# A fused decoder layer on one core: three centrings change engine, and the orders of loads, matmuls and vector work are remade

### Which function is being tuned?

```python
x = x + attn(layernorm(x))      # 16 heads of 16; rotary on q and k; decaying linear attention in
                                # chunks of 128 tokens: (q k^T * decay) v + (q * decay) state;
                                # then rms_norm(.) * rms_w, then @ Wo
x = x + xattn(layernorm(x))     # kv = ctx @ W_k.T + b_k;  sim = (p @ kv) @ kv.T / 16
                                # softmax(layernorm(sim) * ln_gamma + ln_beta) over 256 columns
x = x + ffn(layernorm(x))       # top 2 of 8 experts; sum over e of gate_e * (x @ We[e] + be[e])
```

### What was edited?

The computation stays the same. (1) The subtraction of the mean from the inputs of sequences 1 to 3 goes from GpSimd to ScalarE as an activation with a bias, for which VectorE now writes the negated mean. (2) On GpSimd, the centring `x1_centre` and the scaling `w_o_scale` become one 128x512 operation with a broadcast operand each, where each was two 128x256 operations with a scalar per partition. (3) The two negations of gamma and beta go from GpSimd to ScalarE. (4) The context load moves from the ScalarE queue to the sync queue behind the three projection weights, `x[1]` and `x[2]` come earlier, and `w_r` comes last of the weights. (5) TensorE's idle matmuls at the start (`keep_clock`) go from 10 calls to 5. (6) The order of the calls on all engines is remade: all sixteen decay products come earlier than before among the expert units, sequences 2 and 3 go through their second block side by side, and the four expert products of tile (0, 0) come late.

```diff
+        nmean = two("nmean", [P, TILES])
             load_x(0)
             for n in range(3):
                 load_w(n)
+            sp.dma_start(cin[:]..., ctx...).then_inc(s_ctx, 16)
+            load_x(1)
             sp.dma_start(cst[:, C_COS:], consts[:, C_COS:]).then_inc(s_cst, 16)
-            load_x(1)
+            load_x(2)
             for t in range(TILES):
                 sp.dma_start(b_ctx[t * DC:(t + 1) * DC], b_k.rearrange("(p a) -> p a", a=1)).then_inc(s_bx, 16)
             sp.dma_start(dec[:], decay.rearrange("p (a n) -> p a n", a=2)).then_inc(s_decay, 16)
-            load_x(2)
             load_x(3)
...
# GpSimd
-            def negate():
-                gp.tensor_scalar(gam[:], gam[:], -1.0, None, ALU.mult)
-                gp.tensor_scalar(bet[:], bet[:], -1.0, None, ALU.mult).then_inc(s_negate, 1)
             def w_o_scale():
-                for c in range(KC):
-                    o = gp.tensor_scalar(w_o[:, c, :], w_o[:, c, :], rms_col[:, c:c + 1], None, ALU.mult)
-                o.then_inc(s_w_o_scale, 1)
-            def x_centre(b):
-                for t in range(TILES):
-                    o = gp.tensor_scalar(xc[b % 2][:, t, :], xin[b][:, t, :], mv1[b % 2][:, t, 0:1], None, ALU.subtract)
-                o.then_inc(s_x_centre, 1)
+                gp.tensor_tensor(w_o[:], w_o[:], rms_col[:].unsqueeze(2).to_broadcast([P, KC, D]), ALU.mult).then_inc(s_w_o_scale, 1)
             def x1_centre(b):
-                for t in range(TILES):
-                    o = gp.tensor_scalar(x1[b % 2][:, t, :], x1[b % 2][:, t, :], mv2[b % 2][:, t, 0:1], 1.0 / T,
-                                         ALU.subtract, ALU.subtract)
-                o.then_inc(s_x1_centre, 1)
+                gp.tensor_tensor(x1[b % 2][:], x1[b % 2][:], mean3[b % 2][:].unsqueeze(2).to_broadcast([P, TILES, D]),
+                                 ALU.subtract).then_inc(s_x1_centre, 1)
...
# ScalarE
-            act.dma_start(cin[:]..., ctx...).then_inc(s_ctx, 16)
             act.dma_start(w_ctx[:], w_k).then_inc(s_wx, 16)
+            def negate():
+                act.activation(gam[:], gam[:], ACT.Copy, scale=-1.0)
+                act.activation(bet[:], bet[:], ACT.Copy, scale=-1.0).then_inc(s_negate, 1)
+            def x_centre(b):
+                for t in range(TILES):
+                    o = act.activation(xc[b % 2][:, t, :], xin[b][:, t, :], ACT.Identity, bias=nmean[b % 2][:, t:t + 1])
+                o.then_inc(s_x_centre, 1)
...
# VectorE, x_stats
+                ve.tensor_scalar(nmean[b % 2][:], mv1[b % 2][:, :, 0], -1.0, None, ALU.mult)
...
# TensorE, the start of its list
+            pe.wait_ge(s_wx, 16)
             pe.wait_ge(s_ident, 16)
-            keep_clock(10, 4)
+            w_ctx_T(4)
+            keep_clock(5, 0)
+            pe.wait_ge(s_x_centre0, 1)
+            pe.wait_ge(s_w_ctx_out, 1)
+            x_T(0, 4)
             pe.wait_ge(s_ctx, 16)
-            ctx_T(1, 4)
-            ctx_T(3, 5)
-            ctx_T(0, 6)
-            pe.wait_ge(s_wx, 16)
-            w_ctx_T(7)
+            ctx_T(0, 5)
+            ctx_T(3, 6)
+            ctx_T(1, 7)
             ctx_T(2, 0)
-            pe.wait_ge(s_x_centre0, 1)
-            x_T(0, 1)
-            pe.wait_ge(s_w_ctx_out, 1)
-            kv_product(1, 4)
-            kv_product(0, 6)
-            pe.wait_ge(s_ctx_out, 3)
-            kv_product(2, 4)
-            pe.wait_ge(s_w_qk_low, 2)
-            qk_product(0, 1, 7)
+            pe.wait_ge(s_ctx_out, 1)
+            kv_product(0, 5)
+            pe.wait_ge(s_x_low, 1)
+            qk_product(0, 1, 4)
...
```

More of the change, by code:

```diff
@@ L638, in _ @@
[L638 to L643, removed]
+            kvT_out(0, 5)
+            act.wait_ge(s_x_stats, 2)
+            x_centre(1)
+            act.wait_ge(s_qk_product, 1)
+            qk_out(0, 1, 4)
+            act.wait_ge(s_x_stats, 3)
+            x_centre(2)
+            act.wait_ge(s_qk_product, 2)
+            qk_out(0, 0, 7)
@@ new lines, in _ @@
+            act.wait_ge(s_x_T, 2)
+            x_high(1, 4)
+            act.wait_ge(s_v_product, 1)
+            v_out(0, 1, 5)
+            v_out(0, 0, 5)
+            act.wait_ge(s_kv_T, 1)
+            kv_out(0, 7)
+            act.wait_ge(s_x_T, 3)
+            x_high(2, 0)
+            act.wait_ge(s_kv_product, 2)
+            ctx_out(3, 6)
+            act.wait_ge(s_x_stats, 4)
+            x_centre(3)
+            kvT_out(1, 1)
+            act.wait_ge(s_qk_T, 2)
+            q_out(0, 1, 2)
@@ L644, in _ @@
+            q_out(0, 0, 2)
+            k_out(0, 2)
+            act.wait_ge(s_qk_product, 3)
+            qk_out(1, 0, 4)
+            act.wait_ge(s_gb, 32)
+            negate()
+            act.wait_ge(s_we[0], 16)
+            w_e_high(0, 1)
+            act.wait_ge(s_qk_product, 4)
+            qk_out(1, 1, 7)
+            w_e_high(0, 0)
             act.wait_ge(s_w_o_scale, 1)
             w_o_high()
-            act.wait_ge(s_v_product, 1)
-            v_out(0, 1, 4)
-            v_out(0, 0, 4)
@@ L649, in _ @@
[L649 to L659, removed]
+            act.wait_ge(s_we[1], 16)
+            w_e_high(1, 0)
+            act.wait_ge(s_v_product, 2)
+            v_out(1, 0, 7)
+            v_out(1, 1, 7)
@@ L699, in _ @@
             q_out(2, 1, 6)
[L700 to L704 removed]
+            k_out(2, 6)
+            act.wait_ge(s_qk_T, 8)
+            k_out(3, 2)
+            q_out(3, 0, 2)
+            q_out(3, 1, 2)
+            act.wait_ge(s_attend, 4)
+            att_square(1, 0)
+            act.wait_ge(s_x1_T, 1)
+            x1T_out(0, 5)
+            att_high(1, 0)
+            kv_out(2, 4)
+            act.wait_ge(s_v_product, 3)
+            v_out(2, 0, 6)
+            v_out(2, 1, 6)
             act.wait_ge(s_pkv_product, 1)
@@ L767, in _ @@
             x2_square(1, 0)
+            act.wait_ge(s_attend, 8)
+            att_high(3, 5)
+            act.wait_ge(s_x2_T, 2)
+            h3_high(1, 4)
+            act.wait_ge(s_top_two, 1)
+            gate_exp(0)
+            att_square(3, 5)
+            act.wait_ge(s_kv_T, 4)
+            kv_out(3, 1)
+            act.wait_ge(s_top_two, 2)
+            gate_exp(1)
+            act.wait_ge(s_gate_T, 1)
+            gateT_out(0, 0)
+            act.wait_ge(s_gate_T, 2)
+            gateT_out(1, 3)
@@ L818, in _ @@
+            x2_square(3, 1)
+            act.wait_ge(s_x2_T, 4)
+            h3_high(3, 6)
+            act.wait_ge(s_top_two, 3)
+            gate_exp(3)
+            act.wait_ge(s_gate_T, 3)
+            gateT_out(3, 5)
+            act.wait_ge(s_unit, 18)
+            h3_high(2, 4)
+            act.wait_ge(s_top_two, 4)
+            gate_exp(2)
             act.wait_ge(s_gate_T, 4)
-            gateT_out(3, 4)
+            gateT_out(2, 4)
         @block.vector
@@ L1078, in _ @@
             rotate_add(3)
+            dve.wait_ge(s_square_sum, 1)
+            rms_var(0, 4)
+            dve.wait_ge(s_rms_pow, 1)
+            dve.wait_ge(s_project, 1)
+            residual1(0, 0, 5)
+            residual1(0, 1, 5)
+            dve.wait_ge(s_k_out, 3)
+            q_decay(2, 6)
+            dve.wait_ge(s_residual1, 2)
+            x1_stats(0)
+            dve.wait_ge(s_q_out, 8)
+            dve.wait_ge(s_attend, 4)
+            q_decay(3, 2)
+            dve.wait_ge(s_att_square, 2)
@@ L1079, in _ @@
+            square_add(1)
+            dve.wait_ge(s_att_high, 2)
+            att_low(1, 0)
+            dve.wait_ge(s_square_sum, 2)
+            rms_var(1, 5)
+            dve.wait_ge(s_scores, 5)
+            scores_decay(2, 0, 1)
+            scores_decay(2, 0, 0)
             dve.wait_ge(s_sim_square, 2)
             sim_var(0)
-            dve.wait_ge(s_sim_scale, 1)
+            dve.wait_ge(s_project, 2)
+            dve.wait_ge(s_rms_pow, 2)
+            residual1(1, 0, 6)
+            residual1(1, 1, 6)
@@ L1156, in _ @@
+            dve.wait_ge(s_scores, 8)
+            scores_decay(3, 1, 0)
             dve.wait_ge(s_sim_scale, 3)
@@ L1193, in _ @@
             gates(1)
+            dve.wait_ge(s_square_sum, 4)
+            rms_var(3, 5)
+            dve.wait_ge(s_bias_product, 1)
+            bias_add(0, 0, 0)
+            bias_add(0, 1, 0)
+            dve.wait_ge(s_bias_add, 2)
+            residual1(2, 1, 6)
+            residual1(2, 0, 6)
+            unit_add(0, 0, 1, 7)
+            dve.wait_ge(s_bias_product, 2)
+            bias_add(1, 0, 0)
+            bias_add(1, 1, 0)
+            dve.wait_ge(s_residual1, 6)
+            x1_stats(2)
@@ new lines, in _ @@
+            dve.wait_ge(s_bias_add, 4)
+            dve.wait_ge(s_rms_pow, 4)
+            residual1(3, 0, 4)
+            residual1(3, 1, 4)
+            unit_add(0, 1, 1, 7)
+            dve.wait_ge(s_residual1, 8)
+            x1_stats(3)
+            dve.wait_ge(s_unit_add, 2)
+            unit_add(0, 2, 1, 2)
+            unit_add(1, 0, 1, 1)
+            dve.wait_ge(s_unit_add, 3)
+            unit_add(0, 3, 1, 2)
+            dve.wait_ge(s_unit_add, 4)
```

(275 more changed lines are left out.)

909 lines of the change are left out of this document (281 added, 628 removed).

### Where does the old version spend its time?

How to read it: one execution, slowest core, us unless ns; L and a number is a source line. 1 busy time by engine, 2 the same in 40 slices (tenths; PEclk the granted TensorE clock), 3 DMA queues, 4 the chain that set the end, 5 groups by cost and what they waited for, 6 DMA issues and landing times.

```text
span 139.8 us, 2723 instructions
## 1 busy us (share of the span) xinstructions
PE 124.7 (89%) x1037; PEld 99.7 (71%) x1037; DVE 107.4 (77%) x323; ACT 56.4 (40%) x153; POOL 53.5 (38%) x67
## 2 busy tenths in 40 slices
PE   0995967994589999999989999999999999999990
PEld 0983856683487877798867697788885788888870
DVE  0737938187983988499999999399899599983992
ACT  3219467991804083880840258442211561001000
POOL 8004999999992337330602017500114201000000
PEclk9999999999978999999999999999999999999998
DMA  3989990000000000000000000000200001101012
GB/s 114 313 305 361 331 321 8 0 0 2 0 5 2 0 0 5 0 5 0 0 5 0 0 5 2 0 2 0 80 0 0 0 0 38 42 2 38 0 39 73
DMA packets 8029, 7.33 MB, mean 52 GB/s; under 512 B 2232, under 2 KB 7888, under 8 KB 7888
## 3 DMA queue, kind: packets, MB, share of 16 engines
q1 hardware_dynamic: 6752, 6.81, 14.9%
q10 hardware_dynamic: 1264, 0.34, 1.1%
HBM read 6.11 MB, written 1.05 MB: 51 GB/s over the span
## 4 chain that ended last, share of the span: by engine, by line
PE 56%; DVE 17%; POOL 17%; issue 4%; DMA 2%; ACT 2%; DVEq 0%
PE low L1373 24%; PE high L1373 11%; DVE probs L885 6%; POOL xc L402 4%; PE low L1441 3%; PE high L1378 3%; POOL rot_b L409 3%; PE high L1476 2%; DMA cst<-in_consts 2%; POOL kvS L419 2%; POOL x L432 2%; POOL w_e_lo L384 2%; PE high L1383 2%; DVE qk L873 2%; PE high L1487 2%
## 5 line engine op out<-in xcount | busy, mean ns | idle before, releaser
L985 DVE SCALAR_TENSOR_TENSOR acc<-low,gate_x,acc 128x256 f32<-128x256 f32 x46 | 20.4, 476 | 1.0 <-PE low L1373 0.9
L885 DVE TENSOR_TENSOR probs<-low,dec 128x1024 f32<-128x1024 f32 x16 | 19.1, 1215 | 2.5 <-PE low L1424 2.4
L432 POOL TENSOR_SCALAR x<-x,mv 128x256 f32<-128x256 f32 x8 | 9.9, 1250 | 16.3 <-PE high L1383 12.4
L1373 PE MATMUL low<-w_e_hi,h3T_hi 128*128 128x512 f32 x46 | 15.4, 416 | 0.0
L1373 PE MATMUL low<-w_e_lo,h3T_hi 128*128 128x512 f32 x46 | 14.5, 397 | 0.0
L1373 PE MATMUL low<-w_e_hi,h3T_lo 128*128 128x512 f32 x46 | 14.5, 395 | 0.0
L384 POOL TENSOR_TENSOR w_e_lo<-w_e,w_e_hi 128x512 fp32r<-128x512 f32 x8 | 10.7, 1360 | 0.0
L1373 PEld LDWEIGHTS low<-w_e_hi,h3T_lo 128*128 128x128 f32 x46 | 8.6, 188 | 2.1
L1373 PEld LDWEIGHTS low<-w_e_lo,h3T_hi 128*128 128x128 f32 x46 | 8.7, 189 | 2.1
L380 POOL TENSOR_TENSOR x_rs<-x_ve,nhalf 128x2 f32<-128x2 f32 x4 | 2.8, 695 | 18.4 <-DVE x_ve L933 18.4
L1373 PE MATMUL high<-w_qkv_hi,xT_hi 128*128 128x512 f32 (+1 forms) x32 | 9.3, 373 | 0.0
(11 more groups left out here) (178 smaller groups left out, 306.5 us busy)
## 6 DMA issues: line engine op xcount, KB each, us to landing
w_e<-in_L_ffn_We SPq DMA_DIRECT2D x2, 1024.0 KB, 9.9
xin<-in_x SPq DMA_DIRECT2D x4, 256.0 KB, 6.6
dec<-in_decay SPq DMA_DIRECT2D x1, 1024.0 KB, 7.5
out<-acc SPq DMA_DIRECT2D x8, 128.0 KB, 1.7
cin<-in_ctx ACTq DMA_DIRECT2D x1, 256.0 KB, 4.7
w_qkv<-in_L_attn_Wq SPq DMA_DIRECT2D x1, 256.0 KB, 3.6
w_qkv<-in_L_attn_Wk SPq DMA_DIRECT2D x1, 256.0 KB, 5.0
w_qkv<-in_L_attn_Wv SPq DMA_DIRECT2D x1, 256.0 KB, 5.2
```

Of the source, the lines that this page charges most:

```text
L432: o = gp.tensor_scalar(x1[b % 2][:, t, :], x1[b % 2][:, t, :], mv2[b % 2][:, t, 0:1], 1.0 / T, ALU.subtract, ALU.subtract)
L885: ve.tensor_tensor(probs[:, t, i, :], low[:, 2 * i:2 * i + 2, :].rearrange("p a n -> p (a n)"), dec[:, i, :], ALU.mult).then_inc(s_scores_ ...
L985: ve.scalar_tensor_tensor(out=acc[b % 2][:, t, :], in0=bank(n)[:, (e % 2) * D:(e % 2 + 1) * D], scalar=gate_x[b % 2][:, t, e:e + 1], in1=a ...
L1373: mm = pe.matmul(dst, a[:, c, a_cols], w[:, c, b_cols], start=(n == 0 and c == 0), stop=(n == 2 and c == KC - 1))
```

### How long did it take before?

| | before |
|---|---|
| median of 3 | 141.33 us |
| profiled execution | 141.61 us, span 139.8 us |
| PE busy | 124.7 us (89%) |
| DVE busy | 107.4 us (77%) |
| ACT busy | 56.4 us (40%) |
| POOL busy | 53.5 us (38%) |
| PE in the chain that ended last | 56% |
| DVE and POOL in that chain | 17% each |

### Faster or slower?

Run time went down by 4.4%.

| | before | changed |
|---|---|---|
| median of 10 runs | 141.01 us (139.6 to 143.09) | 134.3 us (133.73 to 135.01) |
| profiled execution | 141.61 us, span 139.8 us | 134.57 us, span 132.3 us |
| PE busy | 124.7 us (89%) | 122.0 us (92%) |
| DVE busy | 107.4 us (77%) | 107.3 us (81%) |
| ACT busy | 56.4 us (40%) | 59.4 us (45%) |

The ratio is 0.956, with a 95% interval from 0.952 to 0.961: 5.6 to 6.8 us faster, and 6.7 us by the medians. Ratios here leave the slower executions of both kernels out and medians do not, so the two can differ by about 1%.

A forecast was written before the change was run, and what follows sets the result against it. GpSimd was taken as the bound from 13.7 to 39 us. Gains of 2.5 (start), 3.0 (holes) and 0.5 us (clock), less 1.5 us of new VectorE waits, gave 4.5 us: 141.3 to about 136.8 us, range 133.0 to 140.2 us.

The forecast's parts named there:

- The start: Before the first projection at 13.7 us: half of 4.63 us of idle matmuls goes, x is transposed before the context; 2.5 us gained.
- The second stage: From 13.7 to 39 us: moving centrings and negations off GpSimd, the bound, wins back 3.0 of TensorE's 6.0 us of holes.
- The slow clock: 6 us at granted clock 0.72 after 39 us cost 1.7 us; shifted work may keep or move it; 0.5 us gained.
- 1.5 us of new waits on VectorE between 45 and 90 us: VectorE, busy 39.13 of 45 us, has too little slack to follow TensorE 6 us ahead; 1.5 us lost.
- The strongest way to the other side: VectorE's order returns all but 1.5 us as waits at 45-90 us, first projections stay slow; about 140 us; within 2%: 0.25.

### Why was the prediction right in its range and wrong in its cause?

The prediction said 136.8 us, faster with a chance of 0.69; measured were 134.3 us, inside the range of 133.0 to 140.2 us. The main cause of the gain is the remade order of the calls with the new start, not the work taken off GpSimd. That is shown: with every moved operation put back on GpSimd and the new orders kept, the kernel took 134.61 us, beside 134.3 us for the changed kernel and 141.0 to 141.2 us before. With the new start and the moved work but the old orders it took 136.74 us, so the orders are worth 2.4 us there. Putting the old start back into the changed kernel gave 137.52 us, so the start is worth 3.2 us there, and orders and moved work together about 3.5 us. That the time fell inside the range is in part luck: the largest term was credited to the work taken off GpSimd, which is worth 0.3 us in the changed kernel, and the new orders had no term of their own. Every term that was given came out more favourable than forecast, and the range reached low enough to hold the sum.

The parts do not add up, so no split holds for every kernel. With the old start kept and the moved work in, the new orders brought the kernel only from 138.38 to 137.52 us. The new orders with neither the new start nor the moved work were not run.

- *The start, 2.5 us.* Right in mechanism and nearly in size. The first projection begins 3.1 us sooner. The prediction did not ask whether the lists behind the start would pass it on. In the old ones little of it is shown to arrive: the new start alone took 140.42 us beside 141.03 us, a ratio of 0.989 with an interval from 0.977 to 1.002. In its profiled execution GpSimd waited for a load until 16.8 us and began the second centring later than before. In the new ones it arrives whole: with the old start put back, 2.2 us of delay lengthened the span by 2.1 to 2.2 us at full clock, and by 3.8 us where 3.4 us at half clock came on top.
- *The second stage, 3.0 of 6.0 us of holes, because "GpSimd is the bound there".* This is the step that failed. The size was low: the holes up to 39 us fell from 6.0 to 1.6 us, and those from the first projection to 90 us from 6.6 to 2.2 us. And the cause was wrong. The moved work alone, in the old orders, did bring the kernel to 138.38 us, so GpSimd stood in the way there. But with the new start and orders and none of the moved work GpSimd was busy 27.18 of 28.36 us, and TensorE still 26.31. A full engine was read as a bound, from a row of busy times that shows no waits; what held TensorE was which calls stood in front of those it waited for. Before, VectorE waited 3.1 us for GpSimd's rotary products before it could hand q and k on; with the moved work alone taken off it did not, and with the new start and orders it did not either, moved work put back or not. In this the two remedies overlap, so their gains do not add up. A small slip beside it: the three centrings are 6.3 us (the third took 1.82 us), not 6.6.
- *The slow clock, 0.5 us.* Too small. The 3.4 us at half clock before are gone, 1.7 us in the profiled execution. Profiles of other kernels had such a stretch behind holes of TensorE, at 13 us, 20 us (6.8 us long, in a hole of 3.6 us and behind it), 33 us or 36 us. But which holes bring it stays open: with the new start and the moved work in the old orders, one execution of four had it and three had a mean clock of 1.000. The Trainium skill, in "TensorE: Matmul & The Clock Gate", section "What's actually happening", says that a throttled clock is TensorE's default and that activity releases it; the rows agree in part, with 0.50 granted 0.92 us after two holes of 1.9 us. Against it, TensorE's first matmuls were granted 1.00 before the change, after 3.8 us in which the trace has no work of it.
- *1.5 us of new waits on VectorE between 45 and 90 us.* They did not come. VectorE is as busy there as before, 39.30 against 39.13 us, and TensorE is busy 44.98 of 45 us: a VectorE at 87% left room for a TensorE that came sooner. This also bounds what the new order of the expert units can have given directly, since TensorE's holes in that stretch were only 0.55 us before.
- *The strongest way to the other side*, that the expert stage takes nearly all of the gain back, about 140 us, did not happen either: TensorE waited 0.02 us in the expert stage up to 90 us, and the first projections ran at a clock of 1.00 behind five idle matmul calls.

What in the orders closes the 1.9 us wait for the decay products (probs) is read from the timeline and not isolated. In the changed kernel the product with v of the first tile starts at 27.7 us, behind its own decay products (done at 26.0 us), and TensorE has projections of the next sequences to do meanwhile; before, TensorE came to it at 38.98 us, after all decay products of the sequence, with nothing left to do. That shifting the constants is not enough is shown: with start and moved work in, and the constants' calls shifted out of the way in the old orders, the kernel took 137.47 us beside 136.74 us without the shifts, and the wait for probs (1.9 us) went into the waits for the rotated q and k (1.8 to 3.8 us).

### What carries over to other kernels?

An engine that is full next to a starving one is not yet its bound: look at which of its calls the starving engine waits for, and what stands in front of them. Where an order is fixed by hand, test work removal and reordering apart; here taking work off GpSimd gained 2.7 us in the old orders and 0.3 us in the new ones. A sooner start is worth only what the next in-order list does not spend waiting for a load, so follow the lists behind it to the next wait for a DMA before counting it.

### What did the runs show of the hardware?

**VectorE beside GpSimd.** Two small VectorE operations that take both inputs from SBUF, in the timeline of the kernel before, with GpSimd's low parts of the expert weights running without a break:

```profile
32.26 5.61 POOL L384 TENSOR_TENSOR w_e_lo<-w_e,w_e_hi 128x512 fp32r<-128x512 f32 x4
34.09 1.38 DVE L837 TENSOR_TENSOR b_e_parts<-b_e,b_e_parts 32x256 fp32r<-32x256 f32 x1
35.49 1.17 DVE L838 TENSOR_TENSOR w_r_hi_lo<-w_r,w_r_hi_lo 128x16 fp32r<-128x16 f32 x1
```

The same two in the changed kernel:

```profile
32.27 0.42 DVE L831 TENSOR_TENSOR b_e_parts<-b_e,b_e_parts 32x256 fp32r<-32x256 f32 x1
32.34 0.83 POOL L406 TENSOR_TENSOR kd<-qk,cst 128x256 f32<-128x256 f32 x1
32.70 0.50 DVE L832 TENSOR_TENSOR w_r_hi_lo<-w_r,w_r_hi_lo 128x16 fp32r<-128x16 f32 x1
```

They took 1.38 and 1.17 us, or 0.42 and 0.50 us, with different work of GpSimd beside them; each of the long ones is about as long as one GpSimd operation (1.36 us). The decay product, which has one input in PSUM, took 1.21 us in both. The Trainium skill, in "SBUF — State Buffer", section "SBUF: two separate sides", says that a VectorE operation with two SBUF inputs and a GpSimd operation take turns on a shared port pair, each for its whole length; the rows agree. So such a call can cost VectorE up to 1 us more where GpSimd is full. It need not: `w_o_lo`, also with two SBUF inputs, took 0.70 us beside the low parts of the expert weights in the changed kernel, and 1.23 us in that kernel with all of the moved work put back. The low parts themselves took 1.49 us each in the changed kernel, against 1.36 us before.

**GpSimd with a scalar per partition.** The centring of x1 as two 128x256 operations (new orders, work put back), and as one 128x512 operation with a broadcast operand (changed kernel); columns are count, then busy us and mean ns of one, then the idle time before them:

```profile
L434 POOL TENSOR_SCALAR x<-x,mv 128x256 f32<-128x256 f32 x8 | 9.1, 1148 | 9.2 <-PE high L1387 5.1 <-DVE eps_sim L921 3.9
```

```profile
L422 POOL TENSOR_TENSOR x<-x,mean 128x512 f32<-128x512 f32 x4 | 4.2, 1042 | 10.3 <-DVE eps_sim L907 5.1 <-PE high L1372 5.1
```

Half the elements took longer than all of them, 1148 against 1042 ns. The old form subtracts twice (the mean, then a constant), which alone does not explain it: the scaling of w_o, one multiplication in both forms, took 923 ns for each half and 1036 ns for the whole.

**The clock at the start.** Ten calls of idle matmuls ahead of the first projection did not secure the clock: in the profiled execution of the changed kernel with the old start it fell to 0.51 at 13.4 us, after holes of 0.8 and 0.55 us. It does not follow from such holes alone: the kernel before, with the same ten calls and holes of 0.8 and 0.6 us, stayed at 1.00 up to 39.9 us. With five calls and the new start it stayed at 1.00.
